# Corner products in four column groups, and the key products of lane 0 taken one slot later

### Which function is being tuned?

```python
def step(S, inp):
    qt, kt, vt, bt, gt = inp
    S = S * jnp.exp(gt)[..., None, None]
    for i in range(nh):                       # nh = 3
        ki, vi, bi = (kt[:, :, i], vt[:, :, i], bt[:, :, i])
        kS = jnp.einsum('bhd,bhde->bhe', ki, S)
        S = S + bi[..., None, None] * (ki[..., None] * (vi - kS)[:, :, None, :])
    o = jnp.einsum('bhd,bhde->bhe', qt, S)
    return (S, o)
...
q = _short_conv(x @ Wq, conv_q)               # 4 taps, then silu; k and v likewise
_, o = jax.lax.scan(step, S0, xs)
```

### Which lines change?

The corner products of the 8 heads go to partitions 0 to 127 of the same bank, head h into the 32 partitions of column group h % 4, at place h // 4, where all had gone to partitions 0 to 31. ScalarE reads them back with four copies, one for each column group (heads j and j + 4), in place of one. VectorE takes the key products of lane 0 in its slot 8, where it had taken them in slot 7.

```diff
--- before.py
+++ after.py
@@ -409,6 +409,7 @@
         PK = pb("PK", [P, NHEAD, P])
         inv = PI[0:R, 0:NHEAD * BK].rearrange("p (h c) -> p h c", h=NHEAD)
         join = PB[0:R, :].rearrange("p (h c) -> p h c", h=NHEAD)
+        corner = PB[:, 0:4 * BK].rearrange("p (g c) -> p g c", g=2)
         quad = PB[:, :].rearrange("p (h c) -> p h c", h=4)
         ptile = lambda m: PP[:, PBANK[m], 0:HALO + P]
         row_bank = lambda l, h: (PA, PK)[l][0:R, h % LH]
@@ -649,7 +650,8 @@
                             pe.wait_ge(join_sb, 3 * run + 2)
                             pe.wait_ge(diag_sb, NBK * (run + 1))
                             for h in range(NHEAD):
-                                mm = pe.matmul(join[0:BK, h], GA[:, h, 0:BK], YF[:, h, BK:R], start=True, stop=True)
+                                j = h % LH
+                                mm = pe.matmul(corner[CT * j:CT * j + CT, h // LH], GA[:, h, 0:BK], YF[:, h, BK:R], start=True, stop=True)
                             mm.then_inc(join_ps, 1)
                         if k in (7, 9) and do_prep:
                             gram(k // 9, c, sc, prep)
@@ -750,7 +752,9 @@
                             op.then_inc(kd_sb, 1)
                         if k == 6 and do_run:
                             act.wait_ge(join_ps, 3 * run + 3)
-                            act.activation(YF[0:BK, :, BK:R], join[0:BK], ACT.Copy).then_inc(join_sb, 1)
+                            for j in range(LH):
+                                op = act.activation(YF[0:BK, j:NHEAD:LH, BK:R], corner[CT * j:CT * j + CT], ACT.Copy)
+                            op.then_inc(join_sb, 1)
                         if k in (8, 9) and do_run:
                             l = k - 8
                             act.wait_ge(z_ps, 2 * run + l + 1)
@@ -885,7 +889,7 @@
                             op = dve.scalar_tensor_tensor(OG[:, h // 2, h % 2], OSB[:, h // 2, h % 2], FB[:, h:h + 1], GSIL[:, h // 2, h % 2], ALU.mult, ALU.mult)
                         if part == 1:
                             op.then_inc(og_sb, 1)
-                    if k in (7, 9) and do_prep:
+                    if k in (8, 9) and do_prep:
                         l = k // 9
                         if part == 0:
                             dve.wait_ge(kk_ps, 2 * prep + l + 1)
```

### What did one profiled run look like?

How to read it: one execution, slowest core, us unless ns; L and a number is a source line. 1 busy time by engine, 2 the same in 40 slices (tenths; PEclk the granted TensorE clock), 3 DMA queues, 4 the chain that set the end, 5 groups by cost and what they waited for, 6 DMA issues and landing times. The chain is left out here.

```text
span 8393.3 us, 425998 instructions
## 1 busy us (share of the span) xinstructions
PE 7601.8 (91%) x155940; PEld 6484.1 (77%) x155940; DVE 6505.2 (78%) x22297; ACT 5331.5 (64%) x19575; POOL 4114.8 (49%) x6333
## 2 busy tenths in 40 slices
PE   4799999999999999999999999999999999979999
PEld 1688888888888888888888888888888888857777
DVE  3888888888888888888888888888888888623333
ACT  2666677766766666767666666766776676523333
POOL 0355555555555555555555555555555555511111
PEclk6799999999999999999999999999999999989999
DMA  2000000000000000000000000000000000010000
GB/s 87 6 10 9 10 10 10 10 9 9 10 9 10 9 10 9 10 9 9 10 9 10 9 9 10 9 9 9 10 10 9 9 10 9 8 31 8 10 7 8
DMA packets 283622, 97.66 MB, mean 12 GB/s; under 512 B 226096, under 2 KB 276544, under 8 KB 281152
## 3 DMA queue, kind: packets, MB, share of 16 engines
q1 hardware_dynamic: 281408, 68.93, 3.8%
HBM read 52.08 MB, written 16.78 MB: 8 GB/s over the span
## 5 line engine op out<-in xcount | busy, mean ns | idle before, releaser
L802 DVE SCALAR_TENSOR_TENSOR CY<-PP,CWV,CY 128x128 f32<-128x128 f32 x4608 | 1585.2, 344 | 102.4 <-ACT CY L721 18.0
L802 DVE SCALAR_TENSOR_TENSOR CY<-PP,CWK,CY 128x128 f32<-128x128 f32 x4608 | 1581.9, 343 | 97.6 <-ACT CY L721 26.9
L1014 POOL TENSOR_TENSOR UM<-U,C 32x256 f32<-32x256 f32 x1536 | 1104.7, 719 | 120.2 <-POOL UM L1014 23.1
L1007 POOL TENSOR_TENSOR Y<-U,C 32x256 f32<-32x256 f32 x768 | 554.0, 721 | 1224.1 <-DVE UQ L895 1183.9
L536 PE MATMUL PI<-T,WB 32*32 32x32 f32 x49152 | 750.2, 196 | 302.1 <-DVE T L811 297.3
L536 PEld LDWEIGHTS PI<-T,WB 32*32 32x32 f32 x49152 | 638.4, 110 | 466.8 <-issue 402.4
L516 PE MATMUL PP<-XT,WV 128*128 128x131 f32 x3072 | 741.5, 324 | 157.8 <-DVE CY L802 99.3
L516 PE MATMUL PP<-XT,WK 128*128 128x131 f32 x3072 | 783.5, 340 | 85.0 <-DVE CY L802 84.8
L721 ACT ACTIVATE CY<-PP,CWK 128x128 f32<-128x128 f32 x1536 | 563.1, 367 | 397.9 <-PE PP L516 387.6
L987 POOL TENSOR_TENSOR S<-R,BETA 96x4 f32<-96x4 f32 x512 | 101.3, 198 | 1421.7 <-DVE R L855 1421.7
L791 ACT ACTIVATE KQ<-CY 128x128 f32<-128x128 f32 x2048 | 738.7, 361 | 7.9
(11 more groups left out here) (228 smaller groups left out, 19287.5 us busy)
## 6 DMA issues: line engine op xcount, KB each, us to landing
EX<-exd SPq DMA_DIRECT2D x768, 32.0 KB, 2.2
exd<-EXS SPq DMA_DIRECT2D x16, 512.0 KB, 2.7
XR<-in_L_attn_x SPq DMA_DIRECT2D x65, 64.0 KB, 2.7
XL<-in_L_attn_x SPq DMA_DIRECT2D x16, 256.0 KB, 2.8
XRES<-in_L_attn_x SPq DMA_DIRECT2D x64, 64.0 KB, 2.7
x<-X SPq DMA_DIRECT2D x64, 64.0 KB, 1.6
XI<-x SPq DMA_DIRECT2D x16, 256.0 KB, 2.8
out<-OUT SPq DMA_DIRECT2D x16, 256.0 KB, 2.3
```

Of the source, the lines that this page charges most:

```text
L802: dve.scalar_tensor_tensor(CY[:, m % RING], ptile(m)[:, s:s + P], taps_of(m)[:, s:s + 1], CY[:, m % RING], ALU.mult, ALU.add).then_inc(tap ...
L1007: pool.tensor_tensor(Y1[r, :, :], U[r, par, :, r], over(first[r, :], [BK, NHEAD, BK], 1), ALU.mult).then_inc(seed_sb, 1)
L1014: pool.tensor_tensor(UM[r, lv], U[r, par, :, r], over(merge[lv][r, :], [BK, NHEAD, BK], 1), ALU.mult).then_inc(made, 1)
```

### How long did it take before?

| what | us |
|---|---|
| median of three runs | 8369.72 |
| lowest and highest | 8326.64, 8416.92 |
| profiled execution, its own time | 8395.38 |
| its span | 8393.3 |
| TensorE busy in the span | 7601.8 (91%) |
| VectorE busy | 6505.2 (78%) |
| ScalarE busy | 5331.5 (64%) |
| GpSimd busy | 4114.8 (49%) |
| mean granted clock of TensorE | 0.938 |

### Did it help?

The kernel needs nearly the same time, 0.43% less.

The changed kernel took 8340.38 us (median of 20 runs, 8318.53 to 8358.48) against 8374.49 us for the kernel before (20 runs): ratio 0.9957, 95% interval 0.9938 to 0.9977, 34 us faster. The time lies in the forecast range of 8200 to 8390 us, but the gain is 34 us where 75 us were forecast. A second comparison (12 runs of the change, 23 of the kernel before) gave ratio 0.9978 (0.9949 to 1.0007).

A forecast was written before the change was run, and what follows sets the result against it. TensorE, busy 6320 of 6900 us in the attention part, was taken to bound it, with VectorE close behind. Of at most 130 us saved, 75 us were counted: 8370 - 75 = 8295 us, range 8200 to 8390.

The forecast's parts named there:

- TensorE's saving: Corner products in four column groups: 1.08 us falls to an estimated 0.55, 0.5 us less each pass, at most 130 us.
- the 60%: Share of the 130 us counted as kept, 75 us, because VectorE or ScalarE ends waits in other slots.
- the key copies of lane 1: ScalarE's copies after the corner copies: ended at 3029.27, second key product began loading at 3030.28; the added copying delays them.
- ScalarE's four copies: Corner read-back: one copy of 0.57 us becomes four of 128 columns, 1.09 us, so some 0.5 us more.
- 1.0 us of slack: Before the second key product: stands against 0.5 us later on ScalarE and 0.5 earlier on TensorE; just enough, sometimes too little.
- The move: VectorE's lane 0 key products one slot later: its 0.41 us wait mostly goes, part comes back at lane 1.
- its other side: Second solve waits for lane 0's products, whose bank it overwrites, and ScalarE adds; 0.3 us net each pass gives 8450 us.

### Why the forecast of 75 us was too high

The direction was right; the sum counted one part of the change as free that was not, and lacked a term. The main cause of the measured outcome: the corner products in four column groups save 80 to 86 us at an equal clock (each kernel's straight line of time against mean granted clock, read at 0.940), moving VectorE's key products of lane 0 one slot later gives back about 30 us of it, because TensorE's second solve then waits for them in one of the four steps that the program goes through in turn, and a mean granted clock of TensorE lower by 0.006 goes with another 20 to 45 us, so that 34 us are left.

**TensorE's saving: near the forecast, by two errors that cancel.** The forecast took 0.5 us for each pass (the stretch from the corner products of one chunk to those of the next), 130 us in all, and let 60% of it count, 75 us; the 60% came from no measured row. The corner products went from 1.08 to 0.43 us at full clock, and from 1.91 to 0.65 us at half clock (1.2 GHz in place of 2.4), so that TensorE was busy with them for 124 us where it had been for 323: some 200 us were saved. The Trainium skill, in "TensorEngine Tiling (Array Packing)", section Theoretical Speedup, gives up to 4 times for a dimension of at most 32; the trace has 2.5 times at full clock. With the groups alone, the kernel was 0.76% faster on one chip (ratio 0.9924, 0.9898 to 0.995), which is 64 us, and 0.59% on another (0.9941, 0.9917 to 0.9965), 49 us; at an equal clock 86 and 80 us, some 40% of the 200.

**Where the rest went: in part to a wait that was hidden before.** ScalarE's key copies (four scaled copies KD out of the bank PK, into which TensorE then writes its key product) end, for lane 0, the heads 0 to 3, 0.91 us after the corner products begin. While these took 1.08 us nobody waited for the copies; now TensorE stands 0.30 us before the key product of lane 0, which begins to load 0.96 us after the corner products in place of 1.23. Waits for key copies were 0.5 us in 2 times before and 39 us in 134 times after, nearly all of them at full clock in two of the four steps. The forecast looked at the key copies of lane 1, which follow the corner copies, and not at those of lane 0, which run beside the products. The Trainium skill, on that same page, section PSUM Bottleneck, says that copies out of PSUM may become the limit once TensorE is faster; the trace agrees with these 39 us, but the copies in question are of another product than the one that was made faster. With the groups alone, the medians of the passes wholly at full clock fell by 0.2 to 0.3 us in three steps of four (27.77 to 27.51 us, 24.12 to 23.89, 25.26 to 25.05) and stayed at 27.6 in the fourth. At half clock the key product came 1.26 us sooner (2.23 to 0.97 us after the corner products), the whole saving. The waits for key copies are 39 to 42 us of the 115 to 120 us that were not kept; what took the rest is not shown.

**ScalarE's four copies: right in size, and their cost is shown only in part.** The forecast had 0.5 us more and 1.0 us of slack. The copies went from 0.57 to 1.09 us, and with four copies alone in the kernel before it was 1 us slower at an equal clock (ratio 1.0032, 1.0001 to 1.0063, at the clock that it was granted). With one copy in place of four in the changed kernel, TensorE waited for the key copies as often (149 times) as with four (134). That kernel was 72 us (±7) faster than the one before at an equal clock, the full change, on another chip, 49 us (±5), so that a cost of the four copies beside the shorter corner products is not ruled out.

**The move: wrong, and the step that failed.** The forecast counted it as free, since it took away 0.41 us of VectorE's waiting. But that idle time cost nothing: VectorE's waits for the key products fell from 321 to 254 us with the move alone, and the kernel became slower, by 0.47% (ratio 1.0047, 1.0022 to 1.0073), 30 us at an equal clock. The forecast had named the mechanism as its other side, TensorE's second solve waiting for the masked products whose bank it overwrites, with 0.3 us in every pass. It is 0.8 to 1 us, in one step of four, and only in those of its passes that are at full clock: the step in which VectorE's slot 8 also holds four products of the output. With the move alone there were 32 such waits and none before, and the passes of that step wholly at full clock went from 27.6 to 28.7 us in the median; moved in that step alone, the kernel lost the same 29 us at an equal clock, and with the move left out there the changed kernel was as fast as with none (90 us faster than before at an equal clock, against 86 and 80 for the groups alone). The pass that the forecast was read from was of another step, so it did not show the crowded slot. In the full change this cost is the difference between 80 and 49 us at an equal clock, measured side by side. There the wait itself was seen only 7 and 16 times in two traces (6 and 14 us), as few of its passes in that step were at full clock throughout; the passes of that step were still 0.8 to 0.9 us longer on average than with the groups alone.

**The clock: a term that the forecast lacked.** The changed kernel had a mean granted clock of 0.935 in both of its series, and the kernel before, beside it in the second, 0.941. The time of the kernel before moves by 7.6 us for 0.001 of clock, that of the changed one by 5.1 there and by 3.3 in its first series, so 0.006 goes with 20 to 45 us: with 49 us gained at an equal clock, 16 us are left between the means, and the ratio was 0.9978. In the first series the kernel before has its clock on record for the profiled run alone (0.938), so there the term is inferred from the second. The changed kernel also follows its line less closely than the kernel before, with a scatter of 8 to 11 us against 4 to 5.

What lowers the clock is open. The move is not needed for it. Four series of runs of kernels with four corner copies (the groups alone twice, the four copies alone, the full change) had a clock below the kernel before beside them by 0.002 to 0.006, and a fifth by 0.001 in only 6 runs; three kernels with one copy had it equal or up to 0.003 above. The error of each difference is 0.001 to 0.002. That points to the copies, the more as the four copies alone, with TensorE's work unchanged, came with 0.004 less; but no trace here shows how ScalarE's copies would act on TensorE's clock, and nothing was tried on it.

### What carries over to other kernels?

When an operation on the busiest engine is made shorter, list what the other engines finish during it, not only what follows it: the first of them that it needs next can cap the gain. Here it was a copy that ended 0.17 us before the old end.

When work is moved to a later slot, read every kind of step that the loop has, and price the move by who overwrites what it reads, not by the idle time that it removes on an engine that does not set the end. The better kernel here is the one with the column groups and no move, or with the move left out in the crowded step.

Where runs of one kernel spread by 1% with the granted clock, differences of half a per cent are better read at an equal clock, and the clock itself as a result of its own, since the change may be what moves it.

### What did the runs show of the hardware?

- One and the same kernel had a mean granted clock of TensorE from 0.933 to 0.952 over three chips, and its time went from 8442 to 8283 us with it, with a scatter of 4 to 5 us about the line of each chip.
- Cutting a copy of 32 partitions by 512 columns into four of 128 took ScalarE from 0.57 to 1.09 us. In the kernel before it was free at an equal clock, but came with a granted clock of TensorE lower by 0.004 (12 runs against 30).
- The gain from four column groups at half clock is larger than at full clock, in time (1.26 us against 0.65) and in ratio (1.91 to 0.65 us is 2.9 times, against 2.5).
- With the move alone, all 32 waits of the second solve for VectorE's masked products stood at full clock. Where the pass began with half clock, the move did not delay that solve (8.17 us after the corner products on average, 8.23 before).
